# Moving the first layer-0 weight transfer ahead of the fifth x tile in a two-layer spectral convolution

## The edit

The transfer of weight part 0 of layer 0 is issued directly behind that of x tile 3 (the fourth); before, it was issued behind tile 7 and five small tables. It needs no wait of its own, since its place (slot 5) holds nothing in the first pass. Parts 1 to 3 stay where they were, and no other instruction is added, removed or altered.

```diff
@@ -426,11 +426,14 @@
                         if st == 0:
                             sp.dma_start(tab[:, :], tab_f32).then_inc(s_tab, 16)
                             sp.dma_start(Rt[:, :, :, :], tab_r[0]).then_inc(s_tab, 16)
+                        if st == 3:
+
+                            load_weights(sp, 0, 0, ahead[0], ahead_in[0])
                     load_skip(sp, 0, s_later)
                     sp.dma_start(D16[:, :], tab_d).then_inc(s_later, 16)
                     sp.dma_start(G16[:, :], tab_g[0]).then_inc(s_later, 16)
-                    for a, (slot, there) in enumerate(zip(ahead, ahead_in)):
-                        load_weights(sp, 0, a, slot, there)
+                    for a in range(1, len(ahead)):
+                        load_weights(sp, 0, a, ahead[a], ahead_in[a])
                     sp.wait_ge(s_later, SKIP_LOADS + 32)
```

## What the kernel has to compute

```
def _L0_conv_ref(X, W_res, b_res, fw0, fw1):
    res = X @ W_res + b_res
    X_ft = jnp.fft.rfft2(jnp.transpose(X, (0, 3, 1, 2)), s=(r, r), norm='ortho')
    w0 = fw0[..., 0] + 1j * fw0[..., 1]
    w1 = fw1[..., 0] + 1j * fw1[..., 1]
    top = jnp.einsum('bixy,ioxy->boxy', X_ft[:, :, :modes, :modes], w0)
    bot = jnp.einsum('bixy,ioxy->boxy', X_ft[:, :, r - modes:, :modes], w1)
    ...
    return jax.nn.silu(Xo + res)

def _L1_conv_ref(x, conv, skip_kernel, skip_bias):
    ...
    out_trunc = jnp.einsum('bxyi,xyio->bxyo', x_ft_trunc, w)
    ...
    return spectral + skip

x = x + _L0_conv_ref(_gn(x), L0_conv_W_res, L0_conv_b_res, L0_conv_fw0, L0_conv_fw1)
x = x + _L1_conv_ref(_gn(x), L1_conv_conv, L1_conv_skip_kernel, L1_conv_skip_bias)
```

## Baseline

| | us |
|---|---|
| median of 2 runs | 369.7 (368.14 to 371.26) |
| the profiled execution's own time | 372.12 |
| span of its slowest core (core 2) | 370.3 |
| spans of all cores | 358.4 to 370.3 |
| PE busy | 287.3 (78%) |
| DVE busy | 240.0 (65%) |
| ACT busy | 178.2 (48%) |
| transfer queue q1 | 87.08 MB, 70.6% of 16 engines' span |

### Its profile

One profiled execution on the slowest core, in us unless ns is written; L12 is line 12 of the kernel. 1 busy time (PEld: TensorE's weight loads), 2 busy tenths in 40 slices (PEclk: granted clock), 3 DMA queues, 4 the chain that ended last, 5 costly groups with the idle time before them and its releaser, 6 DMA issues. The chain is left out here.

```text
span 370.3 us, 7568 instructions; the slowest of 8 cores (358.4 to 370.3 us)
## 1 busy us (share of the span) xinstructions
PE 287.3 (78%) x2932; PEld 179.1 (48%) x2932; DVE 240.0 (65%) x790; ACT 178.2 (48%) x313; POOL 91.8 (25%) x94
## 2 busy tenths in 40 slices
PE   0568777847656779999999999687845978879992
PEld 0112422533232769887778787254325544344441
DVE  0088579937212851487894999786559667677991
ACT  1013411451214745787846455634564477585552
POOL 0000000004000207777877889602010000000000
PEclk9998968997898657999999999856975887698998
DMA  7997999999999923599977883741500097345777
GB/s 199 311 339 248 291 342 333 345 343 328 339 324 339 348 104 111 164 305 251 278 229 206 280 274 108 270 151 37 204 2 0 16 256 300 158 187 210 328 314 288
DMA packets 14232, 87.56 MB, mean 236 GB/s; under 512 B 1812, under 2 KB 2420, under 8 KB 6772
## 3 DMA queue, kind: packets, MB, share of 16 engines
q1 hardware_dynamic: 14196, 87.08, 70.6%
HBM read 68.20 MB, written 18.87 MB: 235 GB/s over the span
## 5 line engine op out<-in xcount | busy, mean ns | idle before, releaser
L1102 POOL TENSOR_TENSOR tiles<-tiles,act_out 128x512 f32<-128x512 f32 x64 | 80.5, 1273 | 30.5 <-ACT act_out L1068 30.0
L995 PE MATMUL Rp<-Wskip,xts 128*128 128x128 f32 x512 | 74.0, 291 | 4.4 <-PEq L599 2.8
L995 PEld LDWEIGHTS Rp<-Wskip,xts 128*128 128x128 f32 x512 | 70.8, 204 | 9.8 <-ACT act_out L1068 3.9
L225 DVE BATCH_NORM_STATS2 bst<-tiles 128x6 f32<-128x64 f32 (+1 forms) x352 | 57.3, 249 | 8.6 <-POOL tiles L1102 8.5
L578 DVE TENSOR_TENSOR S<-Sp,Sh 99x512 f16<-99x512 f32 (+1 forms) x56 | 37.7, 674 | 35.6 <-ACT Sh L571 35.5
L225 DVE BATCH_NORM_STATS2 rows<-tiles 128x6 f32<-128x256 f32 x128 | 42.3, 415 | 26.3 <-DMA tiles<-in_x 26.2
L178 PE MATMUL Yp<-tiles,tab 128*64 128x512 f32 x128 | 37.0, 735 | 23.5 <-DMA Rt<-in_tab_r 13.2
L1068 ACT ACTIVATE act_out<-Rp,itau 128x512 f32<-128x512 f32 x64 | 43.7, 686 | 21.3 <-PE Rp L1007 18.4
L571 ACT ACTIVATE Sh<-Sp,tab 99x512 f16<-99x512 f32 (+1 forms) x56 | 38.3, 687 | 18.9 <-PE Sp L563 17.5
L591 DVE STREAM_TRANSPOSE tiles<-tiles 128x512 f32<-128x512 f32 x64 | 41.1, 680 | 0.0
L1224 PE MATMUL Rp<-tiles,Wskip 32*64 32x512 f32 x512 | 39.8, 740 | 0.8 <-DVE tiles L591 0.8
(11 more groups left out here) (162 smaller groups left out, 291.7 us busy)
## 6 DMA issues: line engine op xcount, KB each, us to landing
tiles<-in_x SPq DMA_DIRECT2D x11, 2048.0 KB, 18.6
xts<-in_xt SPq DMA_DIRECT2D x32, 512.0 KB, 5.7
out<-xts SPq DMA_DIRECT2D x11, 1024.0 KB, 5.2
tiles<-in_fw SPq DMA_DIRECT2D x4, 2048.0 KB, 19.3
more_weights_ahead<-in_fw SPq DMA_DIRECT2D x3, 2048.0 KB, 34.3
S<-in_conv SPq DMA_DIRECT2D x6, 1024.0 KB, 8.2
out<-rows SPq DMA_DIRECT2D x5, 1024.0 KB, 5.1
xts<-in_fw SPq DMA_DIRECT2D x1, 2048.0 KB, 14.9
```

What stands on the lines that cost most here:

```text
L225: return nc.vector.bn_stats(bst[:, st, g, :], tiles.rearrange("p t b (w c) -> p (t b w) c", c=C)[:, :, 2 * g:2 * g + 2])
L995: last = nc.tensor.matmul(Rp[ch % BR][:, P * i:P * i + P], xts[:, u % XT, P * wp:P * wp + P], Wskip[:, :], start=i == 0, stop=False)
L1102: nc.gpsimd.tensor_tensor(chunk(ch), chunk(ch), act_out[:, ch % AO, :], ALU.add).then_inc(x1_ready, 1)
```

## A guess before measuring

Transfers were taken to set the pace through the first pass and layer 0's mixing. Part 5 landing 2.5 us later, a shift later transfers keep, gave 369.7 + 2.3 = 372.0 us, with a little off for faster landings; range 368.8 to 375.0.

## On the chip

Run time went up by 1.5%.

| | before | with the change |
|---|---|---|
| median, us | 370.23 (10 runs) | 374.53 (11 runs) |
| ratio, 95% interval | | 1.0154 (1.0106 to 1.0202) |

The kernel became slower: by 4.3 us between the medians, and by 5.7 us by the ratio (of 369.7; 3.9 to 7.5 by its interval). The ratio is that of the means of the fast runs alone (369.6 and 375.3 us), because in some executions a part of the cores runs at a lower clock, so it is not the quotient of the medians.

What follows compares the result with a forecast made beforehand.

Steps and rivals of the forecast that it cites:

- the push on the last x tiles: First pass, x tiles 4 to 7: the 2 MB transfer takes 6.25 us, fills 2.24 and pushes them back 4.0 us.
- the transform of the last tile: End of the first pass: statistics, transform and the start of the mixing follow tile 7, coming 4.0 us later.
- part 5's way through the empty queue: Mixing of layer 0: bytes start 2.4 us after issue, take 6.25, landing at 101.6 against 99.03, 2.5 us later.
- what the hole is and what the change does to it: Queue while tile 4 waits for statistics of tiles 0 and 1: 2.24 us unused, which the moved 2 MB fills.
- Part 5's issue: Mixing of layer 0: part 5 waits for part 0's product, so is issued at 92.9 us instead of 88.94.
- parts 1 to 4 were to land 2.24 us earlier: Weight queue of layer 0: parts 1 to 4 gain 2.24 us, without help, since parts 0 to 3 were in time.

## Afterwards

### Why the prediction was too low

The prediction forecast 372.0 us, 2.3 above the kernel before; the loss was 4.3 us between medians, 5.7 by the ratio (1.0154, 1.0106 to 1.0202). The direction and the chain of causes held. What failed are sizes in its sum: the push on the last x tiles, forecast at 4.0 us from the hole of a single core, was 4.95 in the mean; the transform of the last tile, put at its old length, added 0.5; and part 5's way through the empty queue, forecast at 8.65 us, took 9.9 in the mean and 11.5 on the core for which it was worked out. One more step was wrong without an effect on the end.

**Main cause.** The 2 MB of weights stand ahead of the last four x tiles in the one queue. TensorE started on the last x tile 4.95 us later (mean of the eight cores of one execution, as all means here), the mixing started 5.43 us later, weight part 5 could be issued only 5.5 us later (92.8 in place of 87.3), because it waits for the product of part 0 to free its place, and the mixing ended 4.1 us later (142.1 in place of 138.0, read at GpSimd's first addition in layer 0's pass). Before the change the queue had a hole of 1.5 us between 28 and 40 us, while x tile 4 waited for the statistics of the first two tiles. The change filled it, and the queue then stood unused for 6.6 us at 76 to 100 us, where only 0.5 us had been unused. That release and not the amount of bytes sets the end: with the transfer of part 4 (2 MB) left out, the changed kernel ended its mixing at 142.6 us, with it at 142.1. And it is the last x tile that counts: with part 0 put directly ahead of that tile alone, the mixing started 7.1 us later and ended 5.5 us later than before, ratio 1.0124.

**Right: what the hole is and what the change does to it.** The prediction read 2.24 us without transfers in the trace of the slowest core, and forecast that they would be filled. On that core (core 2) the three windows from 30 to 33 us went from shares of 0.45, 0.00 and 0.31 to 1.03, 0.83 and 1.00.

**Part 5's issue: right on core 2, by luck in the mean.** It was forecast at 92.9 us, 4.0 later than on core 2 before, and came there at 93.0, 4.1 later. The mean of the cores, 92.8, lies as near only because the mean before was lower, 87.3: it moved by 5.5.

**Too small: the push on the x tiles.** Forecast: 6.25 us for 2 MB, less the 2.24 us of the hole, 4.0 us. On core 2 it was 3.7. But the other cores had other holes: 0.53 to 1.14 us on cores 1, 3, 4 and 6, and there the last tile came 5.3 to 6.1 us later. One core's hole was taken for all eight; the mean was 1.51, which by the same sum gives 4.74, and the mean push was 4.95.

The holes differ by when x tile 4 was free to be issued and by how soon its bytes came. Of each two neighbouring cores (0 and 1, 2 and 3, and so on) one had a small hole. On these four the statistics of the first two tiles ended at 29.3 to 29.8 us and bytes came again 0.9 to 1.0 us later; on the other four they ended at 30.3 to 30.6 us and the bytes came 2.0 to 2.4 us later (read in windows of a quarter us). So the 2.4 us that the prediction read is what the later core of a pair needs. Core 3 before the change, its statistics and its windows:

```profile
19.18 10.54 DVE L225 BATCH_NORM_STATS2 rows<-tiles 128x6 f32<-128x256 f32 x32 [18.17 <-DMA tiles<-in_x]
...
31.00:32.00 1.00, 0.81 (x4) 0.34 (x6) 0.76 (x3) 0.09 (x1) 0.00 (x0) 1.00 0.77 213
32.00:33.00 1.00, 1.00 (x8) 0.33 (x6) 1.00 (x4) 0.00 (x0) 0.00 (x0) 1.00 1.02 426
```

While core 2 moved 74 GB/s between 32 and 33 us, core 3 moved 426. With both at work, from 40 to 76 us, they moved 333 and 335. After the change cores 0 and 1 show it again, from 92 to 96 us (core 0, which waits for the release, then core 1):

```profile
92.00:96.00 4.00, 4.00 (x64) 2.08 (x60) 2.74 (x10) 0.72 (x2) 0.78 (x3) 0.77 0.02 4
```

```profile
92.00:96.00 4.00, 4.00 (x81) 2.15 (x75) 1.38 (x2) 1.98 (x5) 0.00 (x0) 1.00 1.02 430
```

So a hole on one core is partly used by its neighbour. The Trainium skill, "HBM Reference", Specifications (TRN2), states that the two cores of a domain share its bandwidth, that a core alone streams at about 425 GB/s, and that each gets about 358 when both do. These traces agree on the core alone (426 and 430); with both at work they show 333 and 335.

**Put at nothing: a slower transform of the last tile.** The prediction let the start of the mixing follow the last tile by the same 4.0 us. But cores 3, 4 and 6 took 5.35 us for its transform in place of 3.65. Core 4, before, then after the change, and a window after the change (PEclk is the number ahead of the last two):

```profile
57.74 3.65 PE L178 MATMUL Yp<-tiles,tab 128*64 128x512 f32 x16 [0.68 <-DMA tiles<-in_x]
```

```profile
63.71 5.35 PE L178 MATMUL Yp<-tiles,tab 128*64 128x512 f32 x16 [3.32 <-DMA tiles<-in_x]
```

```profile
64.00:68.00 4.00, 4.00 (x14) 1.20 (x12) 4.00 (x13) 0.60 (x1) 0.00 (x0) 0.60 1.00 341
```

After the longer wait for the tile (3.32 us, not 0.68) the granted clock of this stretch is 0.60; from 57 to 61 us before it was 1.00. Between the clock's two levels (1.2 and 2.4 GHz), that is a stay mostly at 1.2 GHz. The wait alone does not tell it: before the change core 3 waited 2.80 us for its last tile and still took 3.65. Over all cores, some of which became faster here, this adds 0.5 us: 5.43 at the start of the mixing less the 4.95 of the tile.

**Too small: part 5 through an empty queue.** Forecast: 2.4 us to the first bytes and 6.25 for 2 MB, 8.65 from issue to product, and so 1.4 us won back against the 10.1 of core 2 before. On cores 1, 3 and 4 it took 8.7 to 8.8 us after the change, and 9.1 on core 6; on core 2, for which it was worked out, 11.5 (93.00 to 104.54), and 10.4 to 11.1 on cores 0, 5 and 7. So core 2 lost 1.4 us in this step, where it was to win as much. In the mean the time from issue to product fell from 11.1 to 9.9 us, nearly the forecast gain: there the miss lies in the two steps ahead of it. On core 2 the first bytes came 2.3 us after the issue and the engines then moved 2.9 MB before the product started (229 GB/s from 95 to 96 us, 328 to 100, 307 to 104 and 319 from there), so more than part 5 was moved: part 6 had been issued by then. The short times are those of the core of each pair whose part 5 was issued first (its first bytes came 0.7 to 0.8 us after the issue), the long ones those of the second (1.7 to 2.3 us). Core 3, which issued part 5 0.8 us ahead of core 2, its issue and a window in which core 2 moved nothing:

```profile
92.20 2.06 SPq L383 DMA_DIRECT2D tiles<-in_fw  x2
...
93.00:94.00 1.00, 1.00 (x26) 0.57 (x20) 0.31 (x2) 0.72 (x2) 0.00 (x0) 1.00 1.22 246
```

Why the second core gets its bytes later was not settled by a run of its own. The 6.25 us had been read where transfers follow one another, not at a restart.

**Wrong in one step: parts 1 to 4 were to land 2.24 us earlier.** Part 4 is issued only when the first pass is over (82.08 us on core 2, 78.40 before), so the queue ran dry once more ahead of it: 2.4 of the 6.6 us unused lie between 76 and 88 us. It cost nothing at the end, as the changed kernel without part 4 shows (142.6 against 142.1).

**Left open.** The ratio's 5.7 us of 369.7 are more than the 4.1 us of the mixing, though these lie inside its interval (3.9 to 7.5). From the start of the first to the end of the last addition of layer 0's pass it took 99.4 us before and 100.3 after the change; over all seven traces, 98.4 to 101.0, with no relation to the change in each. The difference was not traced further. Whether a smaller piece in the hole would have been free wasn't settled either: a quarter of the part, cut off by columns or by partitions, moved at 174 to 226 GB/s and took 2.3 to 3.0 us, more than the hole of 1.5, and those kernels ended their mixing 2.0 and 2.4 us later than before.

### What to carry to other kernels

A prefetch into a hole of a queue can be free at most up to the size of the hole; what exceeds it delays all that stands behind it, and a later hole opens if a transfer behind it waits for work that this delay holds back. Read the hole on every core before you subtract it: here it was 0.53 to 2.72 us long, and the slowest core of the trace had the second largest. Price a transfer at the restart of an empty queue by a restart in the trace, not by the spacing in a full queue, and on the core of a pair that restarts second.

### What the runs showed that was not expected

Cutting the 2 MB transfer of weight part 0 in two, 0.5 MB behind the fourth x tile and 1.5 MB behind the last, made both pieces slow. Counted by the bytes that had moved ahead of them, as if transfers did not overlap, whole parts in these places moved at 313 to 369 GB/s (all cores). The 0.5 MB piece on 32 partitions with rows of 16 KB moved at 178 to 226, the 1.5 MB piece on 96 partitions at 227 to 255. Pieces on all 128 partitions with rows of 4 and 12 KB reached 174 to 213 and 282 to 300. The DMA share of these stretches lay between 0.85 and 1.12 (windows of 2 us from 32 to 34 and 62 to 66 us), so the busy share doesn't reveal the loss, only the bytes do. The Trainium skill, "DMA: Bandwidth & Descriptors", Rules for kernel authors, asks for 128 partitions and at least 1 MiB in one transfer for the full bandwidth. Three of the four pieces break this rule and were slow, which agrees; the 1.5 MB piece on 128 partitions keeps it and still stayed below the whole parts.

After a dry stretch the two cores of a pair did not get their bytes alike. In the four kernels whose queue was empty when part 5 was issued, in all 16 pairs, the core that issued it first had its first bytes after 0.7 to 1.0 us and started the product after 8.3 to 9.7; the other had them after 1.5 to 2.3 us and started it after 10.2 to 11.5. The cause was not sought.
